# Full-width value blocks and a padded gate matrix in a fused attention and mixture-of-experts kernel

**Profiler page.** The page is one execution under the profiler, slowest core; times in us unless marked ns, Lnnn a source line. Parts: engine busy times, 40 slices in busy tenths (PEclk is TensorE's granted clock), DMA queues, the critical chain, the costliest instruction groups (busy, mean ns, idle before and its releaser), DMA issues.

```text
span 831.7 us, 16508 instructions
## 1 busy us (share of the span) xinstructions
PE 692.5 (83%) x5635; PEld 658.5 (79%) x5637; DVE 582.3 (70%) x1177; ACT 395.2 (48%) x899; POOL 437.1 (53%) x479
## 2 busy tenths in 40 slices
PE   3599999999999504599999996999969999999500
PEld 2489999999999403599999995999969999999500
DVE  2879898988787599275566666767657566764168
ACT  1255556555555313154445554555545444653174
POOL 3644564654643257615544556757546555532456
PEclk9599999999999755699999997999989999999855
DMA  9301101111111240204423545345443443322375
GB/s 296 125 15 39 40 26 40 40 32 33 40 40 39 90 107 0 72 21 103 97 48 89 103 103 106 52 103 111 98 103 53 101 92 52 54 40 26 39 231 174
DMA packets 55334, 63.91 MB, mean 77 GB/s; under 512 B 9296, under 2 KB 50512, under 8 KB 55120
## 3 DMA queue, kind: packets, MB, share of 16 engines
q0 software_dynamic: 15360, 21.31, 15.8%
q1 hardware_dynamic: 34784, 40.96, 15.2%
q10 hardware_dynamic: 5104, 0.44, 0.5%
HBM read 38.96 MB, written 23.72 MB: 75 GB/s over the span
## 4 chain that ended last, share of the span: by engine, by line
PE 78%; DVE 9%; issue 5%; DMA 3%; POOL 2%; ACT 2%; SPq 0%; DVEq 0%; ACTq 0%; POOLq 0%
PE banks L760 18%; PE banks L762 17%; PE banks L761 17%; PE banks L870 8%; PE banks L856 5%; PE banks L844 5%; PE banks L975 2%; PE banks L928 2%; POOL oh_id L539 2%; DMA sum_rows<-y_sb,slot_ids 1%; DVE z L1421 1%; PE banks L883 1%; DMA wv_sb<-in_wvT 1%; PE banks L789 1%; PE banks L918 1%
## 5 line engine op out<-in xcount | busy, mean ns | idle before, releaser
L517 POOL DMA_INDIRECT sum_rows<-y_sb,slot_ids x80 | 131.0, 1637 | 189.7 <-ACT y_sb L709 164.3
L719 ACT ACTIVATE hraw<-banks,b_now 128x256 f32<-128x256 f32 x320 | 132.3, 474 | 103.0 <-PE banks L762 91.5
L760 PE MATMUL banks<-xT_hi,w_hi 128*128 128x256 f32 x560 | 163.9, 293 | 0.2
L762 PE MATMUL banks<-xT_hi,w_lo 128*128 128x256 f32 x560 | 160.9, 287 | 0.4 <-issue 0.4
L761 PE MATMUL banks<-xT_lo,w_hi 128*128 128x256 f32 x560 | 160.7, 287 | 0.0
L760 PE MATMUL banks<-w_hi,h_hi 128*128 128x256 f32 x528 | 149.1, 282 | 2.7 <-issue 2.7
L761 PE MATMUL banks<-w_lo,h_hi 128*128 128x256 f32 x528 | 148.7, 282 | 0.0
L762 PE MATMUL banks<-w_hi,h_lo 128*128 128x256 f32 x528 | 148.6, 281 | 0.0
L1365 DVE CAST h_hi<-hraw 128x512 fp32r<-128x512 f32 x160 | 73.2, 457 | 64.6 <-ACT hraw L719 63.6
L1367 DVE TENSOR_TENSOR h_lo<-hraw,h_hi 128x512 fp32r<-128x512 f32 x160 | 113.6, 710 | 5.5
L760 PEld LDWEIGHTS banks<-xT_hi,w_hi 128*128 128x128 f32 x560 | 109.0, 195 | 6.7 <-issue 6.7
(11 more groups left out here) (192 smaller groups left out, 1463.9 us busy)
## 6 DMA issues: line engine op xcount, KB each, us to landing
w1raw<-in_w1T SPq DMA_DIRECT2D x8, 1024.0 KB
w2raw<-in_w SPq DMA_DIRECT2D x8, 1024.0 KB
xn_rows<-xn SPq DMA_DIRECT2D x32, 128.0 KB, 1.7
sum_rows<-xn SPq DMA_DIRECT2D x32, 128.0 KB, 1.8
out<-z SPq DMA_DIRECT2D x16, 256.0 KB, 2.3
res<-sum_rows SPq DMA_DIRECT2D x7, 512.0 KB, 7.5
X<-in_x SPq DMA_DIRECT2D x2, 1280.0 KB, 13.9
xg<-xn_rows,slot_ids POOLq DMA_INDIRECT x80
```

The lines of the kernel that those rows point to most:

```text
L517: g.indirect_dma_start(sum_rows, bass.IndirectOffsetOnAxis(ap=slot_ids[:, st, 1, q:q + 1], axis=0), y_sb[:, u, q, :], None, bounds_check=N ...
L719: a.activation(hraw[:, j // 2, j % 2, :], banks[:, j // 2, (j % 2) * 256:(j % 2 + 1) * 256], ACT.Silu, bias=b1_now[:, (c // SPE) % 2, j:j ...
L760: t_.matmul(o, a_hi, b_hi, start=first, stop=False)
L762: return t_.matmul(o, a_lo, b_hi, start=False, stop=last)
```

**Old kernel.**

| | before |
|---|---|
| median of 3 runs | 832.05 us (831.03 to 833.41) |
| profiled execution | 833.41 us, span 831.7 us |
| PE busy | 692.5 us (83%) |
| PEld busy | 658.5 us (79%) |
| DVE busy | 582.3 us (70%) |
| ACT busy | 395.2 us (48%) |
| POOL busy | 437.1 us (53%) |
| mean granted clock | 0.906 |

**Reference program.**

```python
x = x + xattn(layernorm(x), ctx)      # x (4, 1024, 256), ctx (4, 77, 256), 16 heads of 16
    q = x @ w_q.T + b_q; k, v = split(ctx @ w_kv.T + b_kv)
    values = softmax(q @ k.T / sqrt(16)) @ v
    out = values @ w_out.T + b_out
x = x + moe(layernorm(x))             # 8 experts, top 2, hidden 1024
    scores = softmax(x @ wg)          # wg (256, 8)
    ...                               # capacity, dispatch, silu FFN, combine, layernorm
```

**Change tried.** The layout of a block of VB becomes 128 value columns followed by 8 columns of ones, and every chunk multiplies all 136 columns. The gate matrix is stored as 128 columns, of which 120 are zeros written by GpSimd, and the logits matmul multiplies all 128; its load waits for the clearing. The readers and writers of both follow the layout.

```diff
-    DW = DH + 1
-    VW = HH * DW
+    VW = P + HH
-        wg_sb = sb("wg_sb", [P, DC, NE], f32, A)
+        wg_sb = sb("wg_sb", [P, DC, P], f32, A)
...
-        def columns_of_chunk(j):
-
-            if j == 0:
-                return 0, VW
-            first, last = (JS * j + 1) // NK, (JS * j + JW - 1) // NK
-            return first * DW, (last - first + 1) * DW
...
+            g.memset(wg_sb[:], 0.0).then_inc(sem("wg_cleared"), 1)
...
-                g.tensor_copy(vb[:, bf].rearrange("r j (h w) -> r j h w", w=DW)[:, :, :, DH], head_of_row[:])\
-                    .then_inc(sem("v_ones_made"), 1)
+                g.tensor_copy(vb[:, bf, :, P:VW], head_of_row[:]).then_inc(sem("v_ones_made"), 1)
...
-            act.dma_start(wg_sb[:], wg.rearrange("(c p) e -> p c e", p=P)).then_inc(load_wg, 16)
+            act.wait_ge(sem("wg_cleared"), 1)
+            act.dma_start(wg_sb[:, :, 0:NE], wg.rearrange("(c p) e -> p c e", p=P)).then_inc(load_wg, 16)
...
-                            a_, n_ = columns_of_chunk(j)
-                            m = t_.matmul(banks[:, PV, f * VW + a_:f * VW + a_ + n_], probsT[:, NJ * f + j, :],
-                                          VB[:, ds(((2 * b + f) * NJ + j) * VW + a_, n_)],
+                            m = t_.matmul(banks[:, PV, f * VW:(f + 1) * VW], probsT[:, NJ * f + j, :],
+                                          VB[:, ds(((2 * b + f) * NJ + j) * VW, VW)],
                                           start=(j == 0), stop=(j == NJ - 1))
...
-                        m = t_.matmul(banks[:, PJ, 256:256 + NE], xn2T[:, c, :], wg_sb[:, c, :],
+                        m = t_.matmul(banks[:, PJ, 256:256 + P], xn2T[:, c, :], wg_sb[:, c, :],
...
-                    pv = banks[:, PV, 0:2 * VW].rearrange("p (f h w) -> p f h w", f=2, w=DW)
-                    v.reciprocal(rden[:], pv[:, :, :, DH]).then_inc(sem("rden_made"), 1)
+                    pv = banks[:, PV, 0:2 * VW].rearrange("p (f w) -> p f w", w=VW)
+                    v.reciprocal(rden[:], pv[:, :, P:VW]).then_inc(sem("rden_made"), 1)
...
-                                    pv[:, :, :, 0:DH],
+                                    pv[:, :, 0:P].rearrange("p f (h d) -> p f h d", d=DH),
```

More of the change, by code:

```diff
@@ L217, in xattn_moe_kernel @@
             "load_small load_wq load_wkv load_wo load_ctx load_wg load_b1 load_b2 load_gb load_w1 load_w2 trash_zeroed gates_stored "
-            "cleared half_made tail_consts ident_made masks_made zero_made v_ones_made k_lo_made route_consts "
+            "cleared half_made tail_consts ident_made masks_made wg_cleared zero_made v_ones_made k_lo_made route_consts "
             "rstd1_made x_biased rstd2_made xn1_centred xn2_centred xn2_made column_made b1_copied w_lo_made beta_added rstd3_made z_scaled "
@@ L1110, in spread_values @@
                 dve.wait_ge(sem("v_rows_done"), b * NJ + j + 1)
-                v.tensor_tensor(VB[:].rearrange("r (b f j w) -> r b f j w", b=NB, f=2, j=NJ)[:, b, :, j, :]
-                                .rearrange("r f (h w) -> r f h w", w=DW)[:, :, :, 0:DH],
+                v.tensor_tensor(VB[:].rearrange("r (b f j w) -> r b f j w", b=NB, f=2, j=NJ)[:, b, :, j, 0:P]
+                                .rearrange("r f (h d) -> r f h d", d=DH),
                                 o.rearrange("r (f h d) -> r f h d", f=2, d=DH),
```

**Outcome.** The edit cost 0.62% of the run time.

The changed kernel took 836.58 us (836.19 to 839.23, 7 runs) against 832.17 us before (7 runs beside it). The ratio, estimated from the single runs, is 1.0062, with a 95% interval of 1.0047 to 1.0077. That is 5.2 us slower, inside 3.9 to 6.4 us; the two medians alone differ by 4.4 us.

A forecast was written before the change was run, and what follows sets the result against it. The prediction took TensorE to bound the attention stage: 0.42 us for each of 32 tiles gave at most 13 us, of which it counted on 6 us, so 838 us against 832 us for no change, range 832.5 to 846.

The forecast's parts named there:

- TensorE sets the pace of attention, so its added time lands on the end: Attention stage: TensorE is busy 75.00 of 75.00 us, so its added time reaches the end unless VectorE or a wait holds.
- 0.025 us for each of 16 widened instructions, up to 13 us: Value matmuls: a wide one takes 0.115 us against 0.09, adding 0.40 us a tile; with the logits at most 13 us.
- The 0.09 us for a narrow instruction: Value matmuls of 34 or 51 columns: four take 0.36 us by starts, 0.09 each, read as paced by weight load.
- Waits take up more than half of the 13 us, so 6 us: Runs of narrow value matmuls: waits for probsT that wider matmuls would fill leave under half of 13 us, 6 us.
- the halving: Attention stage: the cut from at most 13 us to the 6 us counted on, for waits for probsT.
- The logits' padding costs hardly 0.02 us a step: Logits matmul: widened from 8 to 128 columns, its four instructions already take 0.11 us each, so hardly 0.02 us is added.
- The layout brings VectorE nothing: VectorE's PSUM reads: a contiguous block replaces strided ones with as many elements moved, so nothing comes off.
- The clearing and its wait at the start are hidden: Kernel start: clearing the gate weights and its wait lie in the first microseconds, where loads hold TensorE.

**Why the forecast time was right and its price for an instruction wrong.**

The main cause: the last value matmul of each group became wide, and the work behind it then starts later, in an attention stage that TensorE paces. A step has four such groups, each of chunks 0, 1 and 2 or of chunks 3 and 4 of one half of the heads. With only chunks 2 and 4 widened, the last of each group, the kernel was slower by a ratio of 1.0053 (4.4 us); with only chunks 1 and 3 widened, equally many instructions and five sixths of the added columns, the ratio was 1.0012 (1.0 us), with 1 inside its interval. The whole change measured 1.0062 (1.0047 to 1.0077), 836.58 us against 832.17.

**TensorE sets the pace of attention, so its added time lands on the end: right.** It is busy for 75.00 of the 75.00 us from 125 to 200 us of the span, before and after. With the blocks padded on to 192 columns the kernel took 863.87 us, 27.3 us more than with 136, while VectorE's busy time between 125 and 200 us fell from 64.53 to 59.84 us.

**0.025 us for each of 16 widened instructions, up to 13 us: wrong.** This is the step that failed. The 0.09 us for a narrow instruction was the whole stretch of a group of four, up to the transposes behind it (0.36 us by starts of matmuls, 0.37 by starts of weight loads), divided by four. It is not even: the narrow loads follow each other at 0.11 us already, and only the last part, from the last value load to the transposes' load, is short, 0.03 us. In the changed kernel the loads are 0.115 us apart and the last part is 0.12. So such a group does get 0.10 us longer, as four times 0.025 says, but nearly all of that is its last instruction's. Widening one inside a group costs about 0.005 us by the loads' spacing, which for eight a step is 1.2 us over 31 steps. With chunks 1 and 3 widened, which are eight a step, the kernel was 1.0 us slower (-0.3 to 2.3), and in the traced execution the stage grew by 0.27 us from its first value matmul to its last. With the blocks at 192 columns six value loads took 0.95 us for 0.77, so columns do set the pace of wide instructions once they take longer than the loads.

The Trainium skill, TensorE: Matmul & The Clock Gate, section "Back-to-back issue gap", says that the spacing in a stream of loads and matmuls is set by both operations. Taken as the longer of the two, that makes a matmul shorter than the load beside it add nothing, and inside the groups this case's trace agrees. The section "LDWEIGHTS (loading the stationary operand)" of that page of the Trainium skill gives the time of a load in ns as its columns divided by 1.2. For 128 columns that is an estimate of 107 ns, and the trace has loads 0.11 us apart.

The cost is at the exit of a group, and it depends on what comes next. In front of the transposes of the probabilities the stretch from the group's first load to theirs grew from 0.37 to 0.47 us; those transposes give part of it back, and up to the transposes of xn behind them it is 0.63 us before and 0.69 after, 0.06 us more. In front of the scores it is 0.57 and 0.67 us, 0.10 more. The first group of a step stands in every other step in front of the transposes of xn for the next pair, with 0.59 and 0.69 us, and in the others in front of the query projection, with 0.68 and 0.69. Why the load behind a narrow matmul can start so early in front of some work and not of other is not shown. With every narrow chunk padded to 102 columns (about 0.115 x 102 / 136 = 0.086 us, under the loads' pace), the loads inside the groups stayed 0.11 us apart, the stretches to the transposes of xn and to the scores measured 0.65 and 0.62 us, and the ratio to the kernel before was 1.0028 (1.0017 to 1.004): a width below the pace is free inside a group, not at its end.

**Waits take up more than half of the 13 us, so 6 us: right in size, for another reason.** The stage grew by 6.13 us, 0.20 us a step, where the sum before the halving has 0.40 for the values. The waits that were counted on, for probsT within runs of narrow instructions, are not there: the narrow loads are 0.11 us apart without one. One other wait takes up an exit of the four, 0.10 us a step: the logits' loads wait for ScalarE's copy of xn2T, and the stretch from the transposes of xn to the logits, with six value instructions in it, is 1.03 us before and 1.02 after. The query projection hides the exit in every other step, about 0.04 us a step, and the transposes of the probabilities give back another 0.04. These leave 0.22 of the 0.40 us, close to the 0.20 measured. No row of the kernel before was behind the halving, and that it came out so near was luck.

**The logits' padding costs hardly 0.02 us a step: right.** Alone it measured a ratio of 0.9997 (0.998 to 1.0015), and from its first load to that of the value group behind it is 0.45 us before and 0.44 after. The loads are 0.11 us apart at either width.

**The layout brings VectorE nothing: right.** With the old layout and the full width the ratio was 1.0058 (1.0038 to 1.0078), the same as for the whole change within the intervals. VectorE's reciprocal of the denominators takes 258 ns in either layout and its scaling of the values 424 ns.

**The clearing and its wait at the start are hidden: right.** The first value matmul starts at 42.11 us after and at 41.92 before, at 41.83 where the logits' padding alone was kept, with the clearing, and at 42.12 with the full width alone, without it.

**What to carry to other kernels.**

Where matmuls are shorter than their weight loads, read the pace from starts of weight loads and ask for every group of them what comes behind its last one: there the width is paid, elsewhere it is nearly free. In this kernel the last width cost nothing in front of a wait for another engine (the logits) and 0.01 us in front of the query projection, but up to 0.10 us in front of transposes or scores. If some chunks must be wide, put the narrow ones last: with chunks 0, 1 and 3 wide and 2 and 4 narrow the kernel kept its time within the interval.

**What the runs showed of the hardware.**

A matmul's price depends on its neighbour. Eight instructions a step widened from 51 columns to 136, none of them the last of its group, lengthened the stage by 0.27 us; eight widened from 34 columns to 136, with the last of each group among them, lengthened it by 4.85 us.

The records of a matmul's start and end both shift with its width. The four logits instructions looked 0.08 us longer by starts with 128 columns than with 8, and 0.10 us longer by ends when they alone were padded; the time of the kernel (ratio 0.9997) and the starts of the loads did not move. A cost of 2.5 us and a gain of 3 us for the logits' padding had been read from these records, and neither was there.
